# One core, eight graph and expert blocks: block ends without GpSimd's drain of its transfer rings

### What is the reference?

```python
x = x + _L0_gnn_ref(_layernorm(x), src, dst, ...)
x = x + _L0_ffn_ref(_layernorm(x)[None], ...)[0]
...
x = x + _L3_gnn_ref(_layernorm(x), ..., edge_index)
x = x + _L3_ffn_ref(_layernorm(x)[None], ...)[0]

def gatv2(x, src, dst, Ws, bs, Wd, bd, attn):      # twice in _L0_gnn_ref
    fs = (x @ Ws + bs).reshape(-1, H, D)
    fd = (x @ Wd + bd).reshape(-1, H, D)
    e = jax.nn.leaky_relu(fs[src] + fd[dst], 0.2)
    logits = jnp.einsum('ehd,hd->eh', e, attn)
    m = jax.ops.segment_max(logits, dst, num_segments=N)
    ex = jnp.exp(logits - m[dst])
    denom = jax.ops.segment_sum(ex, dst, num_segments=N)
    alpha = ex / denom[dst]
    out = jax.ops.segment_sum(alpha[:, :, None] * fs[src], dst, num_segments=N)
    return jax.nn.elu(out)

# _L3_ffn_ref
probs = jax.nn.softmax(x @ router_w, axis=-1)
gates, idx = jax.lax.top_k(probs, TOPK_ROUTED)
gates = gates / jnp.sum(gates, axis=-1, keepdims=True)
dense_g = jnp.sum(jax.nn.one_hot(idx, n_exp, dtype=x.dtype) * gates[..., None], axis=-2)
g = jax.nn.silu(jnp.einsum('bsd,edh->bseh', x, w_gate))
u = jnp.einsum('bsd,edh->bseh', x, w_up)
expert_out = jnp.einsum('bseh,ehd->bsed', g * u, w_down)
routed = jnp.einsum('bse,bsed->bsd', dense_g, expert_out)
shared = jax.nn.silu(x @ ws_gate) * (x @ ws_up) @ ws_down
alpha = jax.nn.sigmoid(x @ sg_w + sg_b)
return alpha * shared + (1.0 - alpha) * routed
```

### What was edited?

Every `nc.Block()` becomes `nc.Block(no_gpsimd_drain=True)`. With it a region ends with a plain drain of the four other engines and the barrier of semaphores, and GpSimd does not drain its transfer rings before it joins the barrier. No computation, transfer or wait inside a region is changed. There are 21 such edits in the source, all alike; three of them:

```diff
@@ -681,7 +681,7 @@
         def narrow(t):
             return m.psum[:, T + t // 4, (t % 4) * P:(t % 4 + 1) * P]
 
-        with nc.Block() as block:
+        with nc.Block(no_gpsimd_drain=True) as block:
             @block.gpsimd
             def _(pool):
                 def gather(n):
...
```

### Where does the old version spend its time?

How to read it: one execution, slowest core, us unless ns; L and a number is a source line. 1 busy time by engine, 2 the same in 40 slices (tenths; PEclk the granted TensorE clock), 3 DMA queues, 4 the chain that set the end, 5 groups by cost and what they waited for, 6 DMA issues and landing times. The chain is left out here.

```text
span 4100.6 us, 41977 instructions
## 1 busy us (share of the span) xinstructions
PE 3037.6 (74%) x12498; PEld 1852.7 (45%) x12498; DVE 1797.9 (44%) x3629; ACT 1242.1 (30%) x1985; POOL 1252.2 (31%) x1118
## 2 busy tenths in 40 slices
PE   4777677756889734553687749789777889889995
PEld 2333233345444433123456425675455545546663
DVE  4588888857366654426357251561321011211111
ACT  0477677734278600111034010550211100000000
POOL 0477677710277777710024000420100000010001
PEclk9999999968989956876789869799888999889998
DMA  7666766642487779954421010111103200135622
GB/s 287 200 189 187 217 193 190 188 155 99 141 251 214 219 241 319 334 189 120 148 74 43 20 64 23 39 45 39 48 5 108 75 33 37 45 137 210 224 99 76
DMA packets 171238, 566.67 MB, mean 138 GB/s; under 512 B 44898, under 2 KB 54498, under 8 KB 167396
## 3 DMA queue, kind: packets, MB, share of 16 engines
q0 software_dynamic: 65840, 275.56, 22.5%
q1 hardware_dynamic: 105268, 289.41, 20.3%
HBM read 566.31 MB, written 69.34 MB: 155 GB/s over the span
## 5 line engine op out<-in xcount | busy, mean ns | idle before, releaser
L822 PE MATMUL psum<-from_hot,to_hot 128*128 128x512 bf16 x2400 | 620.6, 390 | 256.8 <-DVE from_hot L731 189.7
L546 PE MATMUL psum<-weights,HT 128*128 128x384 f32 (+7 forms) x1800 | 569.0, 478 | 29.7 <-DVEq L570 14.5
L690 POOL DMA_INDIRECT source_rows<-from_rows,from_row x320 | 354.2, 1107 | 482.4 <-POOLq L507 385.5
L725 DVE TENSOR_TENSOR summed<-source_rows,target_rows 128x776 f32<-128x776 f32 (+1 forms) x320 | 308.6, 965 | 387.3 <-DMA target_rows<-to_rows,to_row 384.4
L799 ACT ACTIVATE to_hot<-distance,ones 128x640 bf16<-128x640 f16 x480 | 397.4, 828 | 250.9 <-PE psum L825 240.6
L546 PEld LDWEIGHTS psum<-weights,HT 128*128 128x128 f32 x1800 | 338.0, 202 | 259.1 <-issue 72.0
L822 PEld LDWEIGHTS psum<-from_hot,to_hot 128*128 128x128 bf16 x2400 | 215.9, 100 | 527.2 <-issue 169.6
L796 ACT ACTIVATE distance<-iota,minus_to 128x640 f16<-128x640 f16 x480 | 390.0, 813 | 184.8 <-PEq L507 184.8
L966 POOL TENSOR_SCALAR sum_t<-broad,scores 128x640 f32<-128x640 f32 x95 | 181.7, 1919 | 739.4 <-POOLq L1504 638.8
L699 POOL DMA_INDIRECT grid<-score,cell x320 | 350.5, 1095 | 164.0 <-issue 87.5
L690 POOL DMA_INDIRECT target_rows<-to_rows,to_row x320 | 319.4, 998 | 99.1 <-issue 96.7
(11 more groups left out here) (363 smaller groups left out, 4059.4 us busy)
## 6 DMA issues: line engine op xcount, KB each, us to landing
gate<-in_L_ffn_w_gate SPq DMA_DIRECT2D x18, 2304.0 KB, 8.7
up<-in_L_ffn_w_up SPq DMA_DIRECT2D x18, 2304.0 KB, 13.7
down<-in_L_ffn_w_down SPq DMA_DIRECT2D x18, 2304.0 KB, 18.8
HT<-in_L_ffn_Wl SPq DMA_DIRECT2D x32, 768.0 KB, 8.5
weights<-in_L_gnn_W SPq DMA_DIRECT2D x8, 2304.0 KB
log_t<-log_counts SPq DMA_DIRECT2D x50, 320.0 KB, 3.3
weights_turned<-in_L_gnn_W_turned SPq DMA_DIRECT2D x36, 384.0 KB, 4.3
grid<-zeros SPq DMA_DIRECT2D x5, 2560.0 KB, 22.0
```

Of the source, the lines that this page charges most:

```text
L546: ins = nc.tensor.matmul(m.psum[:, 3 * (u % 2) + c, 0:hi - lo], columns[:, k, t * P:(t + 1) * P], weights[:, j % 2, k, lo:hi], start=(k == ...
L690: nc.gpsimd.indirect_dma_start(out=to[:, j], out_offset=None, in_=table, in_offset=bass.IndirectOffsetOnAxis(ap=row[:, n:n + 1], axis=0)). ...
L725: added = steps.mark(nc.vector.tensor_tensor(z, source_rows[:, j], target_rows[:, j], ALU.add))
L822: nc.tensor.matmul(wide(t), to_hot[:, slot, t * P:(t + 1) * P], from_hot[:, slot, 0:512], start=first, stop=last)
```

### How fast was the old version?

| what | value |
|---|---|
| time, median of 3 | 4104.39 us (4098.01 to 4109.56) |
| the profiled execution | 4102.31 us, span 4100.6 us |
| granted TensorE clock, mean | 0.873 of full speed |
| busy: TensorE, VectorE, ScalarE, GpSimd | 74%, 44%, 30%, 31% of the span |

### What happened to the run time?

Change in run time: -0.22%.

| | before | after |
|---|---|---|
| median of 20 runs | 4106.39 us | 4099.69 us |
| lowest to highest | 4097.39 to 4119.17 us | 4083.67 to 4109.22 us |
| ratio | | 0.9978, 95% interval 0.9968 to 0.9988 |
| the profiled execution | 4102.31 us | 4103.67 us |
| busy: TensorE, VectorE, ScalarE, GpSimd | 74%, 44%, 30%, 31% | 74%, 44%, 30%, 31% |

The change gains about 9 us, 0.22% (interval 0.12% to 0.32%, 4.9 to 13.1 us). The two medians lie 6.7 us apart, inside that interval. The two profiled executions are no guide to that: the one of after is 1.4 us longer, since executions of either kernel spread over more than 20 us. The places where the drains stood have to be read one by one.

The account below looks back on a forecast made before the run. Each region's end was taken as bound by the last engine to reach its barrier. Drains gain 8.9 + 1.4 = 10.3 us, barriers 1 us: 4104.4 - 11 = 4093.5 us, 0.27% less; range wider than the sum, as three earlier runs spread over 11 us.

Parts of the forecast that it names:

- A removed drain pays only where GpSimd arrives last: At every region's end: the barrier opens when the last engine arrives, so removing a drain gains only where GpSimd is last.
- 8.9 us at the first `edge_scores`, nothing at the second: First end: barrier opens 8.9 us sooner without the 8.87 us drain; second: SyncE arrives only at 1812.1, no gain.
- 1.4 us after the expert tiles: End of expert_tiles: GpSimd's 1.44 us drain starts at 4061.1, after VectorE's ended at 4057.7; removing it gains 1.4 us.
- Every other drain is short or hidden; it is 0.03 us where GpSimd issued no transfers: Remaining ends: 0.03 us without transfers, as at eleven projection ends; switch_experts' 1.53 us and the last region's drain are hidden.
- The barriers themselves, put at 1 us of gain in all: All 54 barriers: each a few hundredths of a microsecond cheaper or dearer, estimated at 1 us of gain in all.
- The rival: ring space reclaimed later, in GpSimd's own issues: Second edge_scores: 0.05 us more on each of 480 issues would cost 24 us, giving 4118 us; given little weight.

### Why was the prediction right, and where terms of it were off?

The main cause of the gain: after the first `edge_scores` the barrier waited for GpSimd's drain of its transfer rings, 8.87 us. In the trace of before the other engines had arrived by 847.5, GpSimd's stream had ended at 850.3, and the barrier opened at 859.5, right behind the end of the drain at 859.4; after the change it opens 0.2 us behind GpSimd's stream (856.4 to 856.6). With this drain alone put back into the changed kernel the ratio to the kernel before was 1.0005 (0.9989 to 1.0021), the gain gone; with only this drain and that of the expert tiles left out it was 0.9976 (0.9963 to 0.999), against 0.9978 (0.9968 to 0.9988) for the whole change.

Point by point:

- *A removed drain pays only where GpSimd arrives last.* Right. With the drain left out only at `edge_scores`, the same 8.873 us turned up at the start of the attention's region, where GpSimd has nothing else to do and the barrier opens 102 us later. The kernel with the drains left out at the two ends had it there too, for 8.882 us, and gained as much as the whole change (0.9976), so the drain ran in full and no time was seen lost by it. The kernel with `edge_scores` alone changed measured 0.9986 (0.9972 to 1.0), less than the whole change, but its interval holds both.
- *8.9 us at the first `edge_scores`, nothing at the second.* Right. At the second the other engines keep the barrier shut until 1812.4 before and 1812.9 after, while GpSimd's stream is done by 1777.2 and 1779.2, and its drain before the change by 1786.3.
- *1.4 us after the expert tiles.* Right at the barrier, but about half of it is lost again behind it. From the last instruction of GpSimd's stream to the release it was 1.7 us before and 0.2 us after. The last region, from that release to the kernel's own, took 37.8 and 37.9 us in the two kernels that keep the drain at the expert tiles (the kernel before, and the one changed at `edge_scores` alone), and 38.7, 38.5 and 38.8 us in the three that leave it out. Some 0.7 us of the 1.5 reach the end of the kernel. Why the last region is longer was not tried. In a time either is too small to be told apart.
- *Every other drain is short or hidden; it is 0.03 us where GpSimd issued no transfers.* Hidden they all are, but the figure holds only where GpSimd had nothing to do at all. Where it had computed and issued no transfer, its drain took 2.0 to 3.9 us, in four attention regions of the kernel before, and 2.0 us in the first region of all; each ended well ahead of the last arrival. So not every long drain of GpSimd is one of transfer rings:

```profile
L943 POOLq DRAIN  x6: 34/2004/3861, 859.6 to 2929.5; - x6
```

- *The barriers themselves, put at 1 us of gain in all.* Wrong in sign, and a guess: no row stood behind it. In a kernel with empty regions added, twenty of them took 7.0 us with the drain and 8.7 us without it. In the kernel the price can be read from four quiet regions of the GCN block: from the release at the end of the degree computation to that at the end of the second layer 155.7 us pass before (3394.8 to 3550.5) and 156.0 us after (3392.2 to 3548.2), some 0.06 us for each barrier. Where the kernel was changed only at `edge_scores`, or at the two ends, the same stretch is unchanged to 0.01 us. The likely reason is in the queues: before, each of the other four engines has one semaphore instruction behind its drain, after, each has two. By this price 54 barriers lose an estimated 54 x 0.06 = 3.2 us instead of winning 1 us.
- *The rival: ring space reclaimed later, in GpSimd's own issues.* Not seen. In the kernel itself the second `edge_scores` follows 480 undrained transfers after the change, and drained ones before it. Its 480 instructions of GpSimd kept it busy for 525.0 us before and 527.1 us after, while the same count in the first one, where nothing undrained stood in front in either kernel, already differed by 8.2 us (499.1 and 507.3). The stretches that hold the second one, with the end of the work ahead of it, in which GpSimd issues nothing (columns: length, busy us of TensorE, its weight loads, VectorE, ScalarE and GpSimd, granted clock of TensorE, share of transfer engines, GB/s), before and after:

```profile
990.00:1815.00 825.00, 551.25 (x2275) 304.99 (x2275) 405.98 (x867) 279.42 (x364) 525.01 (x480) 0.79 0.74 239
```

```profile
990.00:1815.00 825.00, 561.91 (x2243) 310.00 (x2275) 404.61 (x858) 279.15 (x363) 527.06 (x480) 0.78 0.74 238
```

In a kernel with added regions of nothing but gathers, 480 gathers behind drained ones took 947 ns each, with 0.30 us between them, and so did 120 gathers behind 480 undrained ones. What stays undrained shows only in the next drain, which took 8.4 us for a single gather behind 631 undrained ones, and 0.12 us for a single gather behind drained ones. The changed kernel has no next drain.

The sum with the mended terms is -8.9 - 0.7 + 3.2 = -6.4 us, against a forecast of -11 (8.9 + 1.4 + 1 = 11.3, rounded) and a measured -9 (0.22% of 4106.39; interval -4.9 to -13.1). Both sums lie in the interval, so the time cannot tell them apart: that the forecast of the gain came out with a term of the wrong sign in it is luck, lent by the width of the interval. The forecast time of 4093.5 us is 6 us under the measured 4099.69 us, within its range; 2 us of that is that the kernel before took 4106.39 us and not 4104.39.

The spread of the executions deserves a look. In the two traces of before and after the gain was hidden by `edge_scores`, whose first loop was 6 us longer and whose second region 3.5 us longer after the change. Between other executions a good part of the spread lies in the attention's region behind the first `edge_scores`. The stretches of that region, before and then in the kernel with the drain left out only at `edge_scores` (columns as above):

```profile
859.50:900.00 40.50, 26.36 (x113) 23.38 (x114) 17.69 (x52) 16.05 (x37) 0.00 (x0) 0.50 0.54 219
900.00:973.20 73.20, 62.77 (x489) 55.65 (x487) 59.47 (x190) 51.53 (x124) 0.00 (x0) 0.97 0.21 82
```

```profile
851.20:892.00 40.80, 25.40 (x180) 22.21 (x180) 26.38 (x76) 23.61 (x55) 0.00 (x0) 0.77 0.55 217
892.00:953.50 61.50, 52.46 (x423) 46.70 (x421) 50.92 (x165) 44.11 (x107) 0.00 (x0) 1.00 0.25 97
```

Behind the idle stretch at the barrier TensorE ran at the lower of its two levels (0.50, 1.2 GHz) through the first 40 us in one execution, and at 0.77 in the other, part of the time at 2.4 GHz; the first got through 113 matmuls there, the second through 180, and the region took 113.7 or 102.4 us. It is not the length of the idle stretch: TensorE idled 32.7 us before the region in the kernel before (granted clock 0.50), 23.5 us in the changed kernel (0.50, region 113.5 us), 23.8 us in the kernel with the two ends changed (0.50, region 115.5 us), and 23.6 us in the kernel with `edge_scores` alone changed (0.77).

One thing stays open. The second `edge_scores` region took 719.0, 721.7 and 711.6 us in the three profiled kernels that keep its drain, and 722.5, 725.0 and 724.7 us in the three that do not, though SyncE closes it in all. Work left undrained by the first `edge_scores` cannot be the cause in the last two, as there the drain had run in the attention's region before. Nor are GpSimd's instructions slower: they took 525.0, 523.3 and 526.7 us in the first three and 527.1, 529.6 and 522.8 in the others. These are six single executions, and no run was made for it. The times leave it open too: 10.4 us gained and 6 lost would be a ratio of 0.9989 for the kernel with the two ends changed, just inside its interval (0.9963 to 0.999).

### What carries over to other kernels?

Look for the instruction that opened each barrier, not at how many barriers or drains there are: of 54 ends two waited for GpSimd's drain, and one of them made nearly all of the gain. A drain of transfer rings that only one end waits for can be left out there alone, so that it runs where GpSimd is idle; here that measured the same as leaving all of them out (0.9976 against 0.9978), and it keeps the cheaper barrier elsewhere. When the gain is 0.2% and single executions spread by 0.5%, read the gain from the releases at the place itself and prove it by putting that one piece back.

### What did the runs show of the hardware?

- The drain of GpSimd took 8.87 to 8.89 us behind the 480 indirect transfers of `edge_scores` in every trace that has it, 4.6 us behind 480 gathers, 1.2 us behind 120, 2.5 us behind 30 and 0.12 us behind one, although GpSimd had waited for all of them to land. It took 0.03 us where GpSimd had done nothing, and 2.0 to 3.9 us where it had computed only. The time does not follow the count alone; what sets it was not tried further. The Trainium skill (DMA: Bandwidth & Descriptors, section SWDGE vs HWDGE vs iDMA) says that GpSimd builds the descriptors of its transfers itself and appends them to rings in SBUF, which fits with work left on GpSimd after the data has landed; that it is descriptors which the drain works off, no run here shows.
- The work is put off, not dropped: a drain left out at the end of `edge_scores` took its 8.87 us at the next end that has one, and one drain behind 632 gathers of which 631 were left undrained took 8.4 us.
- A barrier without GpSimd's drain, in which each other engine has two semaphore instructions, is 0.06 us dearer in four quiet regions of the kernel, and 0.09 us among empty regions, than one with the drain and one such instruction each.
